# A graph layer's edge loop: one more turn of lag between score, spread and sum, and slot numbers packed four to a word

**Trace summary.** How to read it: one execution, slowest core, us unless ns; L and a number is a source line. 1 busy time by engine, 2 the same in 40 slices (tenths; PEclk the granted TensorE clock), 3 DMA queues, 4 the chain that set the end, 5 groups by cost and what they waited for, 6 DMA issues and landing times.

```text
span 1304.7 us, 21792 instructions
## 1 busy us (share of the span) xinstructions
PE 650.9 (50%) x5439; PEld 538.1 (41%) x5439; DVE 738.5 (57%) x2939; ACT 351.3 (27%) x1388; POOL 872.4 (67%) x868
## 2 busy tenths in 40 slices
PE   0222121110000000016888888888888888888865
PEld 0100000000000000015777777777777777777753
DVE  8853232322212212005878888888887878788735
ACT  0221111110000000002344444444444434444332
POOL 0777777777777777767777777677677667666001
PEclk9999999999999999997868678777777777777765
DMA  8211010101000000038556555555555455457100
GB/s 285 94 42 33 23 37 17 43 10 43 11 10 11 11 10 11 10 92 304 159 145 167 158 159 158 137 152 157 155 158 153 130 152 158 130 150 141 41 1 25
DMA packets 105335, 126.58 MB, mean 97 GB/s; under 512 B 21294, under 2 KB 88844, under 8 KB 103802
## 3 DMA queue, kind: packets, MB, share of 16 engines
q1 hardware_dynamic: 70490, 69.82, 17.9%
q0 software_dynamic: 34432, 52.44, 16.4%
q10 hardware_dynamic: 288, 2.93, 0.6%
HBM read 107.55 MB, written 17.55 MB: 96 GB/s over the span
## 4 chain that ended last, share of the span: by engine, by line
POOL 32%; PE 29%; issue 15%; DVE 11%; ACTq 5%; ACT 5%; DMA 2%; SPq 1%; DVEq 0%; POOLq 0%
POOL sorted_rows L409 32%; PE psum L667 6%; PE psum L670 6%; PE psum L710 5%; ACTq L543 5%; PE psum L690 3%; PE psum L686 2%; PE psum L648 2%; PE psum L757 2%; DVE hidden L969 1%; DVE weighed L976 1%; ACT onehot_T L491 1%; ACT accs L549 1%; PE psum L651 1%; DVE own L794 1%
## 5 line engine op out<-in xcount | busy, mean ns | idle before, releaser
L423 POOL DMA_INDIRECT got<-dst_table,entries x440 | 448.4, 1019 | 182.4 <-issue 136.4
L409 POOL DMA_INDIRECT sorted_rows<-pay,addr x416 | 415.9, 1000 | 156.7 <-issue 126.5
L648 PE MATMUL psum<-ident_b,onehot 128*126 128x128 bf16 x440 | 64.3, 297 | 286.5 <-DVE onehot L959 286.4
L667 PE MATMUL psum<-window,onehot_T 125*128 125x144 bf16 x1320 | 197.0, 271 | 14.5 <-DMA window<-src_table 7.6
L670 PE MATMUL psum<-edge_w,feat_T 100*128 100x144 bf16 x1320 | 198.2, 272 | 0.0
L648 PEld LDWEIGHTS psum<-ident_b,onehot 128*126 128x126 bf16 x440 | 56.1, 212 | 288.2 <-DVE onehot L959 288.2
L969 DVE TENSOR_TENSOR hidden<-psum,got 128x288 f32<-128x288 f32 x220 | 99.7, 453 | 97.1 <-PE psum L670 78.6
L830 DVE TENSOR_TENSOR edge_rest<-edges,pay 128x256 f32<-128x256 f32 x26 | 11.0, 424 | 249.4 <-ACT pay L449 249.4
L636 PE MATMUL psum<-wp,hcT 65*128 65x480 f32 x50 | 48.5, 1073 | 180.1 <-ACT hcT L462 180.1
L667 PEld LDWEIGHTS psum<-window,onehot_T 125*128 125x128 bf16 x1320 | 122.1, 119 | 26.9 <-issue 8.2
L670 PEld LDWEIGHTS psum<-edge_w,feat_T 100*128 100x128 bf16 x1320 | 132.2, 122 | 0.0
(11 more groups left out here) (175 smaller groups left out, 996.6 us busy)
## 6 DMA issues: line engine op xcount, KB each, us to landing
window<-src_table SPq DMA_DIRECT2D x440, 108.0 KB
got<-dst_table,entries POOLq DMA_INDIRECT x440
sorted_rows<-pay,addr POOLq DMA_INDIRECT x416, 2.1
entries<-sorted_rows SPq DMA_DIRECT2D x4, 1378.0 KB, 10.9
sorted_rows<-pad_rows SPq DMA_DIRECT2D x2, 1430.0 KB, 12.1
sorted_rows<-pad_rows ACTq DMA_DIRECT2D x2, 1430.0 KB, 12.3
src_table<-tab_split SPq DMA_DIRECT2D x5, 540.0 KB
dst_table<-tab_dst SPq DMA_DIRECT2D x5, 507.8 KB
```

Of the source, the lines that this page charges most:

```text
L409: g.indirect_dma_start(sorted_rows, bass.IndirectOffsetOnAxis(ap=addr[0:lanes, c * SPAN + k:c * SPAN + k + 1], axis=0), pay[s][0:lanes, k, ...
L423: g.indirect_dma_start(got[s][:, k, :], None, dst_table, bass.IndirectOffsetOnAxis(ap=entries[:, i * OCT + k, C_DST:C_DST + 1].bitcast(U32 ...
L648: t.transpose(onehot_ps[q][:, k % QUAD, :], onehot[i % TURNED][:, k, :], ident_b[:, :])
L667: t.matmul(o, onehot_T[i % TURNED][0:LO, k, :], window[par][0:LO, k, part * H1:(part + 1) * H1], start=(part == 0), stop=False)
```

**Timings so far.**

| what | us |
|---|---|
| time before, median of 3 runs (lowest to highest) | 1302.39 (1301.42 to 1305.28) |
| the profiled execution's own time | 1306.51 |
| its span in the profile | 1304.7 |
| PE busy / PEld busy | 650.9 (50%) / 538.1 (41%) |
| DVE busy | 738.5 (57%) |
| ACT busy | 351.3 (27%) |
| POOL busy | 872.4 (67%) |

**Task.**

```python
h = relu(layernorm(x))
feat = concat([h[src], edge_attr, h[dst]])            # 144 wide
scores = relu(feat @ W_att1.T + b_att1) @ W_att2.T + b_att2
m = segment_max(scores, src);  e = exp(scores - m[src])
msg = segment_sum(e / segment_sum(e, src)[src] * lin_x[dst], src)
gi = h @ W_ih.T + b_ih;  gh = msg @ W_hh.T + b_hh
r, z = sigmoid(i_r + h_r), sigmoid(i_z + h_z);  n = tanh(i_n + r * h_n)
out = x + where(deg > 0, (1 - z) * n + z * msg, h)
```

**Patch.** The chain from score to sum is stretched: what was done for turn v-1 on the spread side is now done for v-2, and what was done for v-2 on the sum side for v-3; `accumulate` goes from v-3 to v-4 and `keep_accs` from v-4 to v-5. Buffers grow to match. The scores' transpose goes to a spare part of the bank of the second half of the one-hots (bank 1, before: bank 6, which the spread uses), and stands after `hidden_of(v, 2)`. `turn_tiles` is cut in its two halves. The slots' numbers are packed four to a word in base 34 and taken apart in ACT's registers. The one-hots are made two turns ahead. At the end, `mix_states(n - 2)` goes ahead of `gates_from(n)`.

The diff below is cut; its three `turn` functions are ACT's, PE's and DVE's, in this order.

```diff
-GOTS = 5
-TURNED = 3
-FIRST_PIECE = 2 * OCT
+GOTS = 6
+TURNED = 5
+MASKS = 4
+FIRST_PIECE = 3 * OCT
...
-SLOTS = HI + 1 + OCT
+SLOT_BASE = HI + 1 + OCT
...
-        slot_of = sb("slot_of", [1, TILES], I32)
+        slot_fours = sb("slot_fours", [1, TILES // QUAD], I32)
...
-        masked = [mb(f"masked{par}", [P, OCT]) for par in range(2)]
+        masked = [mb(f"masked{s}", [P, OCT]) for s in range(MASKS)]
...
-        score_T = mb("score_T", [PARTS * OCT, P], BF16)
+        score_T = [mb(f"score_T{par}", [PARTS * OCT, P], BF16) for par in range(2)]
...
-        score_T_at = banks[6][0:PARTS * OCT, 0:P // 2].bitcast(BF16)
+        score_T_at = banks[1][0:PARTS * OCT, 384:384 + P // 2].bitcast(BF16)
...
             def keep_score_T(i):
                 act.wait_ge(score_turned, i + 1)
-                if i >= 1:
-                    act.wait_ge(spread_ps, i * 2)
-                s_.activation(score_T[:, :], score_T_at, ACT.Copy).then_inc(score_T_kept, 1)
+                if i >= 2:
+                    act.wait_ge(spread_ps, (i - 1) * 2)
+                s_.activation(score_T[i % 2][:, :], score_T_at, ACT.Copy).then_inc(score_T_kept, 1)
...
             def keep_accs(i):
-                at = [act.value_load(slot_of[0:1, i * OCT + k:i * OCT + k + 1], min_val=0, max_val=SLOTS - 1)
-                      for k in range(OCT)]
+                at = []
+                for q in range(2):
+                    four = act.value_load(slot_fours[0:1, 2 * i + q:2 * i + q + 1], min_val=0,
+                                          max_val=SLOT_BASE ** QUAD - 1)
+                    for _ in range(QUAD - 1):
+                        at.append(four % SLOT_BASE)
+                        four = four // SLOT_BASE
+                    at.append(four)
...
             def turn(v):
-                if 0 <= v - 1 < TURNS:
+                last, before, third = 0 <= v - 1 < TURNS, 0 <= v - 2 < TURNS, 0 <= v - 3 < TURNS
+                if last:
                     score_high_of(v - 1)
-                if 0 <= v - 2 < TURNS:
-                    power_of(v - 2)
+                if third:
+                    power_of(v - 3)
...
-                if 0 <= v - 1 < TURNS:
+                if last:
                     score_mid_of(v - 1)
-                    keep_score_T(v - 1)
-                    keep_onehot_f(v - 1)
-                if 0 <= v - 4 < TURNS:
-                    keep_accs(v - 4)
                 if v + 1 < TURNS:
                     keep_turned(v + 1, 0)
                     keep_turned(v + 1, 1)
-                if 0 <= v - 1 < TURNS:
-                    run_high_of(v - 1)
-                    fade_of(v - 1)
-                    run_mid_of(v - 1)
+                if last:
+                    keep_score_T(v - 1)
+                if before:
+                    keep_onehot_f(v - 2)
+                    run_high_of(v - 2)
+                    fade_of(v - 2)
+                    run_mid_of(v - 2)
+                if 0 <= v - 5 < TURNS:
+                    keep_accs(v - 5)
...
             def turn_scores(i):
                 pe.wait_ge(score_split, i + 1)
+                pe.wait_ge(turned_kept, min(i + 2, TURNS) * 2)
                 if i >= 1:
-                    pe.wait_ge(top_made, i * 2)
+                    pe.wait_ge(score_T_kept, i)
...
             def turn(v):
...
                 if now:
                     hidden_of(v, 0)
-                if before:
-                    shift_edges(v - 2)
+                if third:
+                    shift_edges(v - 3)
+                if now:
+                    hidden_of(v, 1)
+                if v + 1 < TURNS:
+                    turn_tiles(v + 1, 0)
+                if now:
+                    hidden_of(v, 2)
                 if last:
                     turn_scores(v - 1)
-                if now:
-                    hidden_of(v, 1)
-                if last:
-                    spread_scores(v - 1, 0)
-                    spread_scores(v - 1, 1)
-                if now:
-                    hidden_of(v, 2)
                 if v + 1 < TURNS:
-                    turn_tiles(v + 1)
+                    turn_tiles(v + 1, 1)
+                if before:
+                    spread_scores(v - 2, 0)
+                    spread_scores(v - 2, 1)
                 if now:
                     hidden_of(v, 3)
-                if before:
-                    sum_tiles(v - 2)
+                if third:
+                    sum_tiles(v - 3)
...
             def turn(v):
-                now, last, before = v < TURNS, 0 <= v - 1 < TURNS, 0 <= v - 2 < TURNS
-                accs_of = accumulate(v - 3) if 0 <= v - 3 < TURNS else iter(())
+                now, last = v < TURNS, 0 <= v - 1 < TURNS
+                before, third = 0 <= v - 2 < TURNS, 0 <= v - 3 < TURNS
+                accs_of = accumulate(v - 4) if 0 <= v - 4 < TURNS else iter(())
...
                 if last:
                     split_scores(v - 1)
-                if before:
-                    shift_scores(v - 2)
+                if third:
+                    shift_scores(v - 3)
                 next(accs_of, None)
+                if now:
+                    score_tiles(v, 0)
                 if last:
                     split_scores_last(v - 1)
-                if now:
-                    score_tiles(v, 0)
-                next(accs_of, None)
-                if v + 1 < TURNS:
-                    make_onehots(v + 1)
                 next(accs_of, None)
                 if now:
                     add_hidden(v, 1)
                 next(accs_of, None)
-                if before:
-                    scale_rows(v - 2)
+                if v + 2 < TURNS:
+                    make_onehots(v + 2)
+                next(accs_of, None)
+                if third:
+                    scale_rows(v - 3)
...
             for n in range(UNITS + 2):
+                if n >= 2:
+                    mix_states(n - 2)
                 if n < UNITS:
                     gates_from(n)
                 if 0 <= n - 1 < UNITS:
                     new_from(n - 1)
-                if n >= 2:
-                    mix_states(n - 2)
```

More of the change, by code:

```diff
@@ L125, in gnn_kernel @@
         window_at = sb("window_at", [1, TILES // 2], I32)
-        slot_of = sb("slot_of", [1, TILES], I32)
-        accs = sb("accs", [LO, SLOTS, AUG])
+        slot_fours = sb("slot_fours", [1, TILES // QUAD], I32)
+        accs = sb("accs", [LO, SLOT_BASE, AUG])
         sel = sb("sel", [PARTS * OCT, OCT, LO], BF16)
@@ L176, in gnn_kernel @@
         tile_row = eb("tile_row", [P, TILES])
-        valid_f = eb("valid_f", [P, TILES])
+        valid_f = tile_row
         owner = eb("owner", [P, TILES])
@@ L180, in gnn_kernel @@
         is_end = eb("is_end", [1, TILES])
-        aside = eb("aside", [1, TILES])
+        aside = edge_w_rest[0:1, :, :, :].rearrange("p s k f -> p (s k f)")[:, 0:TILES]
         early.close()
@@ L507, in score_high_of @@
                     act.wait_ge(score_turned, i)
-                s_.activation(score_parts[:, 0, :], masked[i % 2][:, :], ACT.Copy).then_inc(score_high, 1)
+                s_.activation(score_parts[:, 0, :], masked[i % MASKS][:, :], ACT.Copy).then_inc(score_high, 1)
             def score_mid_of(i):
@@ L552, in turn @@
             def turn(v):
-                if 0 <= v - 1 < TURNS:
+                last, before, third = 0 <= v - 1 < TURNS, 0 <= v - 2 < TURNS, 0 <= v - 3 < TURNS
+                if last:
                     score_high_of(v - 1)
-                if 0 <= v - 2 < TURNS:
-                    power_of(v - 2)
-                if v - 2 == TURNS - 1:
+                if third:
+                    power_of(v - 3)
+                if v - 3 == TURNS - 1:
                     s_.activation(opened[:, :], ones[0:LO, 0:1], ACT.Sigmoid)
-                if 0 <= v - 1 < TURNS:
+                if last:
                     score_mid_of(v - 1)
-                    keep_score_T(v - 1)
-                    keep_onehot_f(v - 1)
-                if 0 <= v - 4 < TURNS:
-                    keep_accs(v - 4)
                 if v + 1 < TURNS:
@@ L567, in turn @@
                     keep_turned(v + 1, 1)
-                if 0 <= v - 1 < TURNS:
-                    run_high_of(v - 1)
-                    fade_of(v - 1)
-                    run_mid_of(v - 1)
+                if last:
[7 more added lines that the diff above has]
+                    keep_accs(v - 5)
             keep_turned(0, 0)
             keep_turned(0, 1)
-            for v in range(TURNS + 4):
+            for v in range(TURNS + 5):
                 turn(v)
@@ L638, in _, with turn_tiles @@
             entries_v = entries[:, :, :].rearrange("p t w -> p (t w)")
[L640 to L653, removed]
+            def turn_tiles(i, q):
+                pe.wait_ge(onehot_made, i + 1)
+                pe.wait_ge(entries_in[piece_of(i * OCT + q * QUAD)], 16)
+                pe.wait_ge(entries_in[piece_of(i * OCT + q * QUAD + QUAD - 1)], 16)
+                if i >= 1:
```

(78 more changed lines are left out.)

**Predicted.** With PE's stop gone, POOL's gathers were taken as the floor at 10.5 us a turn, and a turn of 10.9 us was counted. The sum was 1302 - 46 (loop) + 8 (extra draining turn) - 1 (end's reordering) = 1263 us, range 1238 to 1290.

**Effect.** Faster: a run takes 3.0% less time than it did.

| what | before | after |
|---|---|---|
| time, median of 4 runs each (lowest to highest), us | 1303.84 (1301.42 to 1310.97) | 1264.72 (1258.49 to 1268.11) |
| ratio of the times, 95% interval | 1 | 0.9698 (0.9667 to 0.9728) |
| span of the profiled execution, us | 1304.7 | 1256.7 |

The account below looks back on a forecast made before the run.

Parts of the forecast that it names:

- the removal of PE's stop at the score transpose: Loop: PE's stop of 1.5 us a turn, 27.5 us in 18 turns, should go with a turn more of lag.
- the shorter loads of slot numbers on ACT: ACT in the loop: eight slot loads, 3.23 us ahead of the copies of sums, shrink to two with twelve remainders and quotients.
- a turn of 10.9 us: Loop of 55 turns: the interval between score transposes falls from 11.73 us, saving 54 x 0.85 = 46 us.
- The new wait: DVE can wait for ACT's slot loads and 1.3 us of copies, now just ahead of the next score split.
- The bound by POOL: Loop: eight gathers a turn at 1.32 us each take 10.5 us, so at most 1.2 us a turn can be had.
- The clock: PE in the loop: mean granted clock 0.76; fewer stops were expected not to make it slower.
- The extra draining turn: After the loop: one more turn to drain costs about 8 us, estimated from a turn less its missing groups.
- The new order of the mix at the end: End part: the reordering gives about 1 us back.
- 46 us of gain in the loop: Loop: 54 intervals, each 0.85 us shorter.
- 7 of loss behind it: Behind the loop: about 8 us lost to the extra draining turn, about 1 given back by the end's reordering.

**Why the prediction held, and where its reasons failed.**

**The time was right: 1263 us were forecast and 1264.7 measured. The main cause was not the one named.** The prediction put the whole gain in the loop on the removal of PE's stop at the score transpose, and let the shorter loads of slot numbers on ACT count for nothing. The runs show that the packed slot numbers are the main cause: added alone to the kernel before, they brought it from 1303.1 to 1265.3 us, as far as the whole change (1264.7 us). In the traces that is 41 us, 26 in the loop and 15 behind it. With the packing alone taken out of the changed kernel, the time rose to 1415.1 us. That is 150 us and not 38: the loads there stand just ahead of the next score split, and DVE waited 3.2 us a turn for its first part, against 1.2 with the packing.

**How eight loads on ACT cost the kernel before its time.** A slot's load keeps ACT's sequencer 275 ns, its register arithmetic 147 and its check 18:

```profile
L543 ACTq TENSOR_LOAD <-slot_of x440: 271/275/476, 636.6 to 1257.2; - x147
L543 ACTq FUSED_REGOPS  x440: 147/147/169, 637.1 to 1257.5; - x147
L543 ACTq SEQ_ASSERT  x440: 18/18/18, 637.3 to 1257.7; - x147
```

(The line of the loads in the kernel before: sequencer instructions, count, lowest/median/highest ns, first and last start.) Eight times 440 ns is 3.5 us of ACT's sequencer a turn. The engine stood idle for nearly all of it, 138.7 us ahead of 42 groups of slot copies from 650 to 1150 us. What stands behind them in ACT's program comes late: the copies of the one-hots and of the running maxima (`run_parts`). DVE waited 19.2 us in 500 for the latter, 0.45 us a turn. With packed slots that wait fell to 0.3 us, and the interval by 0.48 us a turn, as these lines and the starts of the transposes show (DVE's waits from 650 to 1150 us, first of before, then of the kernel with packed slots alone):

```profile
DVE run_rest L1022 <- ACT run_parts L524: 19.2, 22, 1.1
```

```profile
DVE run_rest L1035 <- ACT run_parts L524: 0.3, 1, 0.3
```

The Trainium skill, "TensorE: Matmul & The Clock Gate", section "Architectural detail: the array is 16× 32×32, not 1× 128×128", says that ACT works strictly in order. These rows agree: the copy of the maxima waited behind loads that it doesn't need.

The page of before had said it: in the chain that ended last, the slot loads of L543 held 5% of the span, and 8.9% of the stretch from 650 to 1150 us, 44 us.

```profile
POOL 32%; PE 29%; issue 15%; DVE 11%; ACTq 5%; ACT 5%; DMA 2%; SPq 1%; DVEq 0%; POOLq 0%
```

The table of waits hid it. It put the same 3.23 us, turn after turn, down to DVE's accumulation, though the eight sums to be copied had ended about 10 us before the copies began. A wait that is equally long in each turn, ahead of an instruction with register addresses, was here the price of the addresses.

**Step that failed: "a turn of 10.9 us" by the stop's removal.** PE waited 1.5 us a turn at the score transpose, and the prediction took a turn 0.85 us shorter from that stop's going. The interval came out at 10.95 us, against 11.73 before. Of these 0.78 us, 0.48 came with the packing alone (11.25 us), with PE's stop still there. The other changes brought 0.30 us more, 16 us in the loop. Half of that came in the first four turns: the fifth score transpose started at 641.1 us in the changed kernel and at 647.7 with packed slots alone, though the first had started 1.5 us later. From there on a turn took 11.06 and 11.23 us.

Nor did PE stand less. Its stop at the score transpose shrank from 63.9 us in 500 to 23.4, but two other waits grew in its place, as PE's waits in the changed kernel from 650 to 1150 us show:

```profile
PE psum L707 <- DVE run_parts L1047: 30.9, 36, 1.0
PE psum L719 <- DVE acc L1076: 26.1, 28, 1.1
PE psum L687 <- DVE score_parts L1013: 23.4, 21, 1.3
```

Busy time in the same stretch (PE, PEld, DVE, ACT, POOL, granted clock, DMA share, GB/s), first of before, then of the changed kernel:

```profile
650.00:1150.00 500.00, 425.66 (x4059) 377.31 (x4058) 406.26 (x1831) 217.19 (x896) 354.44 (x350) 0.75 0.55 152
650.00:1150.00 500.00, 419.36 (x4265) 365.57 (x4263) 422.72 (x1938) 238.25 (x948) 384.12 (x375) 0.83 0.59 161
```

PE stood 74.3 us of the 500 before and 80.6 after. What fell is its busy time for one matmul, 104.9 to 98.3 ns on average, with the higher clock; at 95 matmuls a turn that is 0.6 us.

The stop does cost. With the slot copies moved to a place where ACT is idle anyway, putting the stop back raised the time from 1233.4 to 1299.4 us; put back in the change as made, from 1264.7 to 1390.9. Both are prices within the kernel of longer lag, whose spreads stand later in PE's turn. With the packing in place, the rest of the change as made brought nothing (1265.3 to 1264.7 us), since the new wait below came with it.

**The new wait was named, and not priced.** The prediction said that DVE could wait for the slot copies, which now stand just ahead of the next score split. DVE waits there 21.2 us of 200, 1.2 us a turn. Moving the copies ahead of the running maxima's first part took this wait away and brought 1264.7 down to 1233.4 us, the largest gain of any single step here after the packing. Whether the packed slots with this move alone, without the longer lag, would come as far was not tried.

**The bound by POOL was right.** From 140 gathers in 200 us, less the wait for free buffers, the prediction took 10.5 us a turn as the floor. The kernel with the earlier copies reached 10.51 us, and its chain of waits from 650 to 1150 us is all POOL and its issue.

**The clock: right that fewer stops don't lower it; its worth was left out.** The mean granted clock from 650 to 1150 us was 0.75 before, 0.76 with packed slots alone, 0.83 in the changed kernel, 0.85 with the earlier copies, and 0.64 and 0.73 where the stop was put back in these last two, in this order. In the changed kernel with the stop back, the same three matmuls took 0.35 us ahead of a stop and 0.57 behind it, the rates of 2.4 and 1.2 GHz:

```profile
872.94 0.35 PE L678 MATMUL psum<-edge_w,feat_T 100*128 100x144 bf16 x3
873.50 0.35 PE L707 MATMUL psum<-run_parts,onehot_T 125*128 125x3 bf16 x8 [0.21 <-DVE run_parts L1047]
876.47 0.28 PE L687 MATMUL psum<-ident_b,score_parts 128*24 128x128 bf16 x1 [2.62 <-DVE score_parts L1013]
876.69 0.54 PE L675 MATMUL psum<-window,onehot_T 125*128 125x144 bf16 x3
877.02 0.57 PE L678 MATMUL psum<-edge_w,feat_T 100*128 100x144 bf16 x3
```

The Trainium skill, "TensorE: Matmul & The Clock Gate", section "HAM oscillation — how this bites in real kernels", tells of a kernel whose clock falls at each wait and which pays for it in the work behind. The trace agrees in part: not every stop here brought the clock down. With the earlier copies and the stop back, a wait of 1.16 us at 866.3 us did, and one of 1.16 us at 856.1 us did not.

The work behind is where most of the 66 us went. The stop was back at 1.2 us a turn, but PE was busy in 432 us of 500 with it and without it, for 4035 and 4536 matmuls. That is 107.0 and 95.2 ns for one, at 95 matmuls 1.1 us a turn, of the 1.24 us by which the turn grew.

**The end: one term right, two left out.** The extra draining turn was put at 8 us and measured 7.8: from the last score transpose to the last slot copy 23.8 us in the changed kernel, 16.0 with packed slots alone. But before it was 24.1 us, since the last two slot copies each waited 3.89 us for loads, which no other work hides. The gain of these 8 us was missing in the sum. So was the part behind the last slot copy, 45.3 us before and 38.7 both with packed slots alone and after: before, PE had stood idle 8.35 us when it came to its first norm transposes, and its mean granted clock in this part was 0.50, against 0.67 after. The new order of the mix at the end, put at 1 us, measured 0.9 with ranges that overlap by nearly their whole width; whether it does anything is open.

**Why the number still came out.** That 1263 met 1264.7 so closely is luck. The prediction had 46 us of gain in the loop (measured 42.5 in the traces) and 7 of loss behind it (a gain of 7.0). That makes 39 us forecast and 48 between the traces. The medians differ by 39 us only because the profiled run was the fastest of four. On this sum one would have kept the lag and thought the packing a detail, when the packing alone does as much as both.

**What to carry to other kernels.**

- A register load or address computation on an engine that works in order is work of that engine, though the table of busy time doesn't count it. Add it to the engine's turn (here 3.5 of 11.7 us), and look for its sequencer's share in the chain of waits before the waits between engines are read.
- More lag between stages paid here only once nothing else stood in front of what the stages wait for. Place bookkeeping where its engine already waits: here the same instructions, three steps earlier in ACT's turn, were worth 31 us.
- When a change has several parts, time each alone. Here one part held the whole gain, and the rest without it made the kernel 110 us slower.

**What the runs showed of the hardware.**

- Remainders and quotients by 34 of a register are cheap on ACT: 120 ns (median) of register arithmetic ahead of each copy, where the plain address took 46 ns, against 275 ns for a load from SBUF.

```profile
L555 ACTq FUSED_REGOPS  x440: 97/120/162, 637.7 to 1224.6; - x147
```

(The line of the slot copies with packed slots alone.)

- With packed slots alone the loop runs for up to five turns on end at 10.3 us each and then slips. The sums of PE (L716) take 1.74 us each in the good turns. In the slips they take 3.35, the rate of 1.2 GHz. The mean of 11.25 us is made of these good turns and of the longer ones around a slip. What starts a slip was not tried.

```profile
865.64 1.74 PE psum L716 x16
875.94 1.74 PE psum L716 x16
887.19 3.35 PE psum L716 x16
```

(From the chain of waits, 650 to 1150 us.)
